# Start and end of a language-model tower kernel rearranged: weights in three transfers, one constant tile, one zeroing on GpSimd, and another order of the last projections and feed-forwards

**Trace summary.** How to read it: one execution, slowest core, us unless ns; L and a number is a source line. 1 busy time by engine, 2 the same in 40 slices (tenths; PEclk the granted TensorE clock), 3 DMA queues, 4 the chain that set the end, 5 groups by cost and what they waited for, 6 DMA issues and landing times.

```text
span 386.2 us, 8637 instructions
## 1 busy us (share of the span) xinstructions
PE 377.4 (98%) x3311; PEld 343.6 (89%) x3311; DVE 285.2 (74%) x579; ACT 194.0 (50%) x376; POOL 84.6 (22%) x134
## 2 busy tenths in 40 slices
PE   7999999999999999999999999999999999999996
PEld 5687888999989999899999999899998999989995
DVE  5878856888658784788748886587847887488674
ACT  3568466635436554445546354365544545463210
POOL 5601220007200180004500072001800013001223
PEclk9999999999999999999999999999999999999999
DMA  6700020002010021001110020100210000100011
GB/s 210 213 5 2 2 58 0 2 2 57 3 56 2 1 59 56 0 2 29 29 56 2 2 56 2 56 0 2 58 54 2 2 2 0 56 0 2 2 56 55
DMA packets 8274, 12.04 MB, mean 31 GB/s; under 512 B 1051, under 2 KB 6961, under 8 KB 8241
## 3 DMA queue, kind: packets, MB, share of 16 engines
q1 hardware_dynamic: 6288, 5.94, 4.7%
q0 software_dynamic: 1536, 4.33, 4.1%
q10 hardware_dynamic: 416, 1.28, 1.0%
HBM read 7.36 MB, written 4.19 MB: 30 GB/s over the span
## 4 chain that ended last, share of the span: by engine, by line
PE 87%; ACT 4%; POOL 2%; DVE 2%; issue 2%; DMA 1%; DVEq 0%; ACTq 0%; SPq 0%
PE ps L385 82%; PE ps L457 3%; PE ps L420 2%; ACT k_group L754 1%; POOL emb L347 1%; POOL emb L311 1%; DMA idx_sb<-in_idx 1%; DVE wts L1037 1%; ACT q_group L754 1%; ACT wo_hi L754 0%; ACT st_hi L754 0%; DVE st L938 0%; ACT y_hi L754 0%; PE ps L425 0%; DVE y_lo L974 0%
## 5 line engine op out<-in xcount | busy, mean ns | idle before, releaser
L1037 DVE TENSOR_TENSOR wts<-ps,cst 128x512 f32<-128x512 f32 x128 | 84.1, 682 | 3.7 <-PE ps L385 3.1
L385 PE MATMUL ps<-wo_hi,at_hi 128*128 128x256 f32 x256 | 73.6, 287 | 0.0
L385 PE MATMUL ps<-wo_lo,at_hi 128*128 128x256 f32 x256 | 72.1, 282 | 0.0
L385 PE MATMUL ps<-wo_hi,at_lo 128*128 128x256 f32 x256 | 71.8, 281 | 0.0
L337 POOL TENSOR_TENSOR ln_ve<-ln_mv,cst 128x2 f32<-128x2 f32 (+1 forms) x33 | 6.6, 199 | 283.5 <-DVE ln_mv L967 263.7
L385 PE MATMUL ps<-wqkv_hi,y_hi 128*128 128x352 f32 x192 | 64.3, 335 | 0.8 <-DVE y_lo L974 0.8
L385 PE MATMUL ps<-wts,V 128*64 128x128 f32 x1024 | 63.0, 276 | 0.0
L385 PE MATMUL ps<-wqkv_lo,y_hi 128*128 128x352 f32 x192 | 61.9, 322 | 0.0
L385 PE MATMUL ps<-wqkv_hi,y_lo 128*128 128x352 f32 x192 | 61.6, 321 | 0.0
L1061 DVE TENSOR_TENSOR at_lo<-ps,at_hi 128x512 fp32r<-128x512 f32 x64 | 43.9, 686 | 23.6 <-ACT at_hi L754 23.4
L763 ACT ACTIVATE V<-ps,ln_rstd 128x352 f32<-128x352 f32 x64 | 35.4, 555 | 48.8 <-PE ps L385 48.7
(11 more groups left out here) (96 smaller groups left out, 608.5 us busy)
## 6 DMA issues: line engine op xcount, KB each, us to landing
out_h<-outb SPq DMA_DIRECT2D x7, 512.0 KB, 2.8
wts<-in_wqkv ACTq DMA_DIRECT2D x1, 1056.0 KB, 5.9
outb<-in_wo SPq DMA_DIRECT2D x1, 1024.0 KB, 8.2
emb<-in_table,idx_cur POOLq DMA_INDIRECT x28, 2.9
raw_ff<-in_wff SPq DMA_DIRECT2D x1, 256.0 KB, 3.0
out_h<-outb SPq DMA_DIRECT2D x1, 256.0 KB, 2.1
out_h<-outb SPq DMA_DIRECT2D x2, 128.0 KB, 1.7
cst<-in_consts ACTq DMA_DIRECT2D x1, 198.5 KB, 2.7
```

What stands on the lines that cost most here:

```text
L385: return nc.tensor.matmul(*args, skip_group_check=True, **kw)
L1037: tt(wts[:, c % 2, g * HG:(g + 1) * HG, :], ps[:, 5 + n % 2, :].rearrange("p (h t) -> p h t", t=P), causal.unsqueeze(1).to_broadcast([P, H ...
```

**Timings so far.**

- median of 3 runs: 387.7 us
- the profiled execution: 388.04 us, span 386.2 us
- TensorE busy: 377.4 us (98%)
- VectorE busy: 285.2 us (74%)
- ScalarE busy: 194.0 us (50%)
- GpSimd busy: 84.6 us (22%)
- granted TensorE clock, mean: 0.998 of full
- chain that ended last: PE 87%, ACT 4%, POOL 2%, DVE 2%, issue 2%, DMA 1%

**Task.**

```python
def attn(query, W_Q, W_K, W_V, W_O):
    q, k = einsum('btd,hdo->btho', query, W_Q), einsum('btd,hdo->btho', query, W_K)
    V = einsum('btd,hde->bthe', query, W_V)
    q, k = tanh(q) * (PI / 4), tanh(k) * (PI / 4)
    heads = cos(q) * cumsum(cos(k) * V, axis=1) + sin(q) * cumsum(sin(k) * V, axis=1)
    denom = cos(q) * cumsum(cos(k), axis=1) + sin(q) * cumsum(sin(k), axis=1) + 1e-6
    return einsum('deh,bthe->btd', W_O, heads / denom)
def ffn(x, W, b, lora_down, lora_up, down_aux, up_aux):
    return x @ W.T + b + x @ (up_aux @ (lora_up @ (lora_down @ down_aux))).T
h = W[x] + 2.0 * einsum('dr,rbs->bsd', lora_B, lora_A[:, x])
h = h + attn(layernorm(h), W_Q, W_K, W_V, W_O)
h = h + ffn(layernorm(h), W, b, lora_down, lora_up, down_aux, up_aux)
```

**Change tried.** The LoRA B rows, until now loaded by a transfer of their own, are 256 more columns of the tile of constants. The weights come by three transfers in place of one; of the three thirds the first (2) is prepared as before, and the other two are centred and split later, after the transposed input of batch 0. GpSimd zeroes q_group in place of VectorE, ahead of its gathers. The low-rank products use another PSUM bank. In the last batch, both remaining output projections run ahead of the feed-forwards, the turned second part has a bank of its own, and VectorE's additions of the feed-forward come after the last low part.

```diff
-N_CONST = C_TILE + C
+C_LORA_B = C_TILE + C
+N_CONST = C_LORA_B + D
...
-        raw_lb, low1, low2, lb2 = (h1[:, 1, i, :] for i in range(4))
+        low1, low2, lb2 = (h1[:, 1, i, :] for i in range(1, 4))
+        raw_lb = cst[:, C_LORA_B:C_LORA_B + D]
...
-            return ps[:, 5, :] if is_end(b) else misc
+            return ps[:, (5, 2, 5)[pair], :] if is_end(b) else misc
...
-            sp.dma_start(raw_lb, lb_t).then_inc(s_lb, 16)
...
             nc.gpsimd.memset(warm[:, :], 1.0).then_inc(s_warm, 1)
+            nc.gpsimd.memset(q_group[:, :, :].bitcast(F32), 0.0).then_inc(s_gzero, 1)
             pool.wait_ge(s_idx, 16)
...
             w_sums(2)
             w_sums(0)
+            keep_warm(1)
             first_turn_a()
-            w_sums(1)
+            keep_warm(1)
             first_lora()
             low_rank(0)
             second_turn_a()
             turn_y(0, b0, 0)
             lora(b0, 1)
             low_rank(1)
-            keep_warm(1)
             qkv(b0, 0)
             turn_y(0, b0, 1)
-            for n in range(1, C):
+            qkv(b0, 1)
+            w_sums(1)
+            for n in range(2, C):
                 qkv(b0, n)
...
             out_proj(e, (C - 2) * PAIRS, (C - 1) * PAIRS)
+            out_proj(e, (C - 1) * PAIRS, C * PAIRS)
+            turn_y(1, e, 1)
             ffn(e, 0)
-            turn_y(1, e, 1)
-            out_proj(e, (C - 1) * PAIRS, C * PAIRS)
+            turn_y(1, e, 2)
             pe.wait_ge(*misc_read.pop())
             ffn(e, 1)
-            turn_y(1, e, 2)
             ffn(e, 2)
...
-            act.dma_start(raw_qkv, wqkv.rearrange("(k p) n -> p k n", p=P)).then_inc(s_wqkv, 16)
+            for j in (2, 0, 1):
+                cols = slice(j * THIRD, (j + 1) * THIRD)
+                act.dma_start(raw_qkv[:, :, cols], wqkv[:, cols].rearrange("(k p) n -> p k n", p=P))\
+                    .then_inc(s_wqkv[j], 16)
...
-            centred_hi(2, 0)
...
+            y_hi(0, y1_hi, b0, 1)
             v_copy(b0, 0)
-            y_hi(0, y1_hi, b0, 1)
             v_copy(b0, 1)
+            centred_hi(2, 0)
+            v_copy(b0, 2)
             centred_hi(3, 1)
-            for n in range(2, C):
-                v_copy(b0, n)
+            v_copy(b0, 3)
...
-            for x in (k_group, q_group):
-                last = nc.vector.memset(x[:, :, :].bitcast(F32), 0.0)
-            last.then_inc(s_gzero, 1)
-            dve.wait_ge(s_lb, 16)
+            nc.vector.memset(k_group[:, :, :].bitcast(F32), 0.0).then_inc(s_gzero, 1)
+            dve.wait_ge(s_cst, 16)
             nc.vector.tensor_scalar(lb2, raw_lb, LORA_SCALE, None, ALU.mult).then_inc(s_lb2, 1)
-            dve.wait_ge(s_cst, 16)
...
             centre(1, 2)
+            centred_lo(1, 2).then_inc(s_wdone, 1)
             first_copies(0)
-            centre(2, 0)
             first_stack()
-            centred_lo(1, 2).then_inc(s_wdone, 1)
             first_copies(1)
             add_lora(b0, 0)
+            norm_sums(0, h1[:, 0, :, :], (s_h1, 1), b0, 0)
             second_stack()
-            norm_stats(0, h1[:, 0, :, :], (s_h1, 1), b0, 0)
             y_lo(0, y1_hi, y1_lo, b0, 0)
+            norm_whole(0, b0, 0)
             add_lora(b0, 1)
             norm_stats(0, h1[:, 0, :, :], (s_h1, 2), b0, 1)
             y_lo(0, y1_hi, y1_lo, b0, 1)
+            centre(2, 0)
             centre(3, 1)
+            a_copies(Batch(1))
             centred_lo(2, 0)
             centred_lo(3, 1).then_inc(s_wdone, 1)
...
             y_lo(1, y2_hi, y2_lo, e, 0)
             add_attention(e, 1)
             norm_stats(1, h2, (s_h2, done(e, 2, 2)), e, 1)
+            add_attention(e, 2)
             y_lo(1, y2_hi, y2_lo, e, 1)
-            add_ffn(e, 0)
-            add_attention(e, 2)
             norm_stats(1, h2, (s_h2, done(e, 2, 3)), e, 2)
             y_lo(1, y2_hi, y2_lo, e, 2)
+            add_ffn(e, 0)
             add_ffn(e, 1)
             add_ffn(e, 2)
```

More of the change, by code:

```diff
@@ L100, in tiles, with tower @@
     return slice(2 * part, 2 * part + 2)
-def tower(nc, idx, table, wqkv, wo, wff, ld_t, lu_t, da, ua_t, lb_t, bias, consts, out):
+def tower(nc, idx, table, wqkv, wo, wff, ld_t, lu_t, da, ua_t, bias, consts, out):
     with ExitStack() as ctx:
@@ L174, in tower @@
         qt_ps, kt_ps = ps[:, 5, :], ps[:, 6, :]
-        low_ps = ps[:, 0, :]
+        low_ps = ps[:, 2, :]
         low_pair = low_ps.rearrange("p (k n) -> p k n", n=D)
         misc = ps[:, 7, :]
-        s_cst, s_idx, s_wqkv, s_wo, s_lb, s_factors, s_ff, s_bias = (
-            sem(n) for n in ("cst_loaded", "idx_loaded", "wqkv_loaded", "wo_loaded", "lora_b_loaded",
+        s_wqkv = [sem(f"wqkv_third{i}_loaded") for i in range(3)]
+        s_cst, s_idx, s_wo, s_factors, s_ff, s_bias = (
+            sem(n) for n in ("cst_loaded", "idx_loaded", "wo_loaded",
                              "low_rank_loaded", "wff_loaded", "bias_loaded"))
@@ L399, in low_rank @@
                     pe.wait_ge(s_factors, 16 * FACTORS)
-                    pe.wait_ge(s_wc, 2)
+                    pe.wait_ge(s_wc, 1)
                     mm(low_ps[0:4, 0:D], raw_ld[0:100, 0:4], raw_da[0:100, :], start=True, stop=True).then_inc(s_low, 1)
@@ L434, in w_sums @@
             def w_sums(j):
-                pe.wait_ge(s_wqkv, 16)
+                pe.wait_ge(s_wqkv[j], 16)
                 for k in range(KD):
@@ L789, in k_groups @@
                 act.wait_ge(s_kmix, done(b, 1, 1))
-                act.wait_ge(s_gzero, 1)
+                act.wait_ge(s_gzero, 2)
                 for g in range(G):
@@ L842, in _ @@
             b0 = Batch(0)
[L843 to L846, removed]
+            for c in range(C - 1):
+                lora_tiles(c)
+            lora_tiles(C - 1).then_inc(s_lbs, 1)
             centred_hi(1, 2)
@@ L958, in norm_stats, with norm_sums @@
             def norm_stats(which, x, ready, b, pair):
+                norm_sums(which, x, ready, b, pair)
+                norm_whole(which, b, pair)
+            def norm_sums(which, x, ready, b, pair):
                 dve.wait_ge(*ready)
@@ L963, in norm_stats, with norm_whole @@
                 last.then_inc(s_stats[which], 1)
+            def norm_whole(which, b, pair):
+                part = tiles(b, pair, which == 1)
                 dve.wait_ge(s_cst, 16)
@@ L1155, in lo @@
                         y_lo(1, y2_hi, y2_lo, prev, pair)
+                if not last and not first:
+                    a_copies(nxt)
                 if not last:
-                    a_copies(nxt)
                     a_to_stack(nxt)
@@ L1263, in constants @@
     import numpy as np
-    a = np.zeros((P, N_CONST), np.float32)
+    a = np.zeros((P, C_LORA_B), np.float32)
     row = np.arange(P)
@@ L1298 @@
         "ua_t": np.asarray(L0_ffn_up_aux).T,
-        "lb_t": np.tile(np.asarray(L0_tok_lora_B).T, (C * COPIES, 1)),
         "bias": np.asarray(L0_ffn_b),
-        "consts": constants(),
+        "consts": np.concatenate([constants(), np.tile(np.asarray(L0_tok_lora_B).T, (C * COPIES, 1))], axis=1),
     }
```

**Effect.** The edit hardly moved the run time (+0.41%).

The changed kernel takes 389.72 us (median of 12 runs, 388.65 to 390.84). In the same rounds the kernel before took 387.79 us. The ratio is 1.0041, with a 95% interval of 1.0022 to 1.006: slower, by about 1.6 us.

What follows compares the result with a forecast made beforehand. TensorE, busy 98% of the span, left only start and end waits to give time. Start 0.1 us worse, end 0.3 better, plus small batch 0 gains: about 0.4 us gained, 387.3 us, range 386.4 to 388.4 us.

Steps and rivals of the forecast that it cites:

- The start is 0 to 0.2 us worse: Start of the kernel: VectorE's two low parts still end at about 20.9 us, so the start loses 0 to 0.2 us.
- Everything ahead of 16.27 us is absorbed by GpSimd's deviation: Start: earlier weights, earlier LoRA rows and shorter VectorE queue gain nothing; ScalarE's first value copy awaits GpSimd until 16.27 us.
- The zeroing on GpSimd: Start: zeroing 2048 elements takes about 1.8 to 2.5 us and fits GpSimd's idle 2.87 us before the first gather.
- The way to a slower kernel that the prediction named: Start: zeroing over 4 us makes gathers and deviations 1.4 us later, 388.8 us; slower by over 0.2% had chance 0.16.
- The end gives 0.3 us: Last batch: projections first let the last feed-forward begin about 0.5 us earlier; 0.3 us gained in all.
- The four additions in a row: End, VectorE: four additions of 0.48 us behind y_lo, so the last ends only about 0.35 us earlier.
- The three close stores: End of the kernel: three stores come close together, named beside the additions in expecting 0.3 us; no size of its own.
- Small gains in waiting of batch 0: Batch 0: small gains in waiting, given no size of their own, within a sum of about 0.4 us gained.

**Why the prediction was wrong.**

**The main cause.** The change made the kernel 1.6 us slower because the preparation of the weights comes later: two of the three thirds are centred and split later, and the column sums of one are taken later. With this alone put back, and the new transfers, the zeroing on GpSimd and the new end kept, the kernel took 387.43 us beside 388.00 us for the kernel before. The changed kernel took 389.72 us beside 387.79 us. It costs in two ways. The first projection that needs these weights waits for VectorE's low parts: 1.38 us later at full clock. And TensorE has its clock at half for some microseconds in most executions: 8 of 12, against 5 of 47 of the kernel before. Those "fallen" executions (mean granted clock 0.996 of full or less) took 390.19 us in the median, the "clean" others 388.77 us.

**"The start is 0 to 0.2 us worse": this step failed.** The prediction ended VectorE's two low parts of the weights, which the next projection needs, at about 20.9 us. With the clock at full they ended at 22.36 us (20.73 us before) and the projection began 1.38 us later, in a run of the changed kernel with more warming matmuls. Two terms were missed:

- VectorE copies the LoRA columns of batch 1 ahead of the low parts now, and those columns come by a gather that lands at about 20.5 us. VectorE stood 1.14 us for it, with ScalarE's first high part ready since 19.29 us. The diff showed the move. The timeline before showed the copy at 20.65 us without a wait, and I didn't ask how much earlier its data had been there. It can't have been much: with the old order and the new transfers, the copy still waited 0.15 us, until 20.43 us. In the trace a low part whose inputs are ready stands behind a copy whose input isn't. The Trainium skill has the rule ("TensorE: Matmul & The Clock Gate", Architectural detail: the array is 16× 32×32, not 1× 128×128): ScalarE and VectorE take their instructions strictly first in, first out. The trace agrees: VectorE stood the 1.14 us although the low part behind the copy could have run.
- ScalarE makes the last third's high part behind a copy of values that itself waits for a projection. With this part ahead of that copy and the LoRA copy back in its place, the low parts ran from 19.06 to 20.87 us and the projection began at 21.16 us. Clean executions then took 387.43, 387.64 and 388.35 us. How the two terms share the 1.38 us is open: with the LoRA copy alone moved back, the clean executions were three, from 387.93 to 388.98 us.

**The clock: not in the prediction at all.** It took TensorE's work as unchanged and so its speed too. In the profiled execution of the changed kernel TensorE stands 1.15 us and 0.39 us between 8.9 and 11.1 us, and the granted clock is 0.50 from about 12.1 to 18.9 us. A matmul of 352 columns takes 0.49 us there and 0.32 us later. The projection of the third tile begins at 20.26 us, against 18.03 us in the run with more warming, whose clock was still full. Part of this is absorbed by the wait for the gather, which is gone at the slow clock, and 1.65 us remain at the projection behind the low parts (24.06 against 22.41 us). The two levels are those that the Trainium skill names ("TensorE: Matmul & The Clock Gate", Part 1, What's actually happening: half rate, 1.2 GHz, and full rate, 2.4 GHz), and the trace agrees, with windows at 0.50 and 1.00.

What exactly makes the clock fall is open. It fell in 3 of 7 executions with more warming, in 5 of 6 with the last third's sums moved early, in 9 of 12 with the LoRA copy moved back, in 9 of 12 with the high part moved ahead as well, and in 3 of 11 with the whole preparation put back. So only the whole order of before brought it towards the rate of before (5 of 47), and no single gap accounts for it. Filling the gap with the column sums, in place of one warming call, left 5 of 6 fallen, so a lack of matmuls there isn't all of it. Whether the earlier weights raise the rate a little, 3 of 11 is too few to tell. That a fall costs time is shown within single kernels: 390.19 against 388.77 us in the changed one, 390.29 against 387.64 us in the one with both orders mended. It can also cost nothing, where a wait for the gather hides it: with the last third's sums early, three fallen executions took 388.68 to 389.03 us and the clean one 388.77 us. That the late preparation makes them frequent is shown by the counts: 34 of 49 over all kernels that have it, whole or mended in one or two places, against 3 of 11 with everything but it and 10 of 69 over all kernels without it.

**"Everything ahead of 16.27 us is absorbed by GpSimd's deviation": missed, at little cost at full clock.** ScalarE now makes the high part y_hi of the second half ahead of its first copy of values, and y_hi waits for a transposition by TensorE. At full clock, in the run with more warming, y_hi began at 16.35 us and the copy at 16.84 us; the second copy, with no y_hi ahead of it any more, began at 17.42 us, against 17.52 us before. At half clock y_hi began at 18.18 us and the first copy at 18.67 us, though the deviation was ready at 16.17 us as before. So TensorE, and no longer GpSimd, set the pace.

**The zeroing on GpSimd: right.** It was sized at 1.8 to 2.5 us and took 1.81 us, ended at 2.79 us and delayed no gather. The way to a slower kernel that the prediction named, over 4 us of zeroing, did not happen. The first gather began 0.39 us later, at 4.30 us, because the indices landed later. With the preparation put back it began at 4.39 us and the kernel took 387.43 us, so that this costs nothing.

**"The end gives 0.3 us": right in the mechanism, undersized.** The last batch's projections were put ahead of its feed-forwards. This alone, on the kernel before, took 387.43 us, ratio 0.9983 [0.9969, 0.9996]. Its clean executions took 0.66 us less. The second feed-forward covers the last high part and some of the low part, as foreseen, and the last feed-forward began 0.74 us earlier (counted from the four transpositions), not 0.5 us. The four additions in a row were counted as four times 0.48 us and as a brake. They took 1.65 us, and the last ended 0.5 us behind the last matmul, as before. The three close stores didn't hold one another up: from the end of the last addition to the end of the span it is 2.5 us, against 2.4 us before.

**"Small gains in waiting of batch 0", about 0.2 us in the sum: no row had shown them.** With the new start but the old preparation, clean executions took 387.24 us in the median, and with the old start 387.33 us, so at most about 0.1 us is left for them.

**What to carry to other kernels.**

When an operation is moved forward in an engine's order, ask when its data arrive, not only when it ran. One that ran without a wait may have had its data for a long time or for a moment, and everything ready behind it will stand until they come. Moving preparation work at a thin start can also change how often the clock falls, and putting the matmuls alone back needn't mend it, so compare the granted clock by windows of a microsecond and over many executions: one profile can't tell a kernel that falls in two executions of three from one that falls in one of ten.

**What the runs showed that I had not expected.**

The clock fell behind short pauses: 1.15 and 0.39 us in the changed kernel, and 0.39 and 0.38 us, with smaller ones between, in the kernel with the last third's sums moved early. But pauses as short don't always bring it down. With the LoRA copy and the high part both moved, the profiled execution had pauses of 0.82, 0.39, 0.38 and 0.96 us and kept 1.00 throughout, and so did the kernel before with 0.85 us at 6.4 us and 0.76 us at 17.5 us. So the pauses seen here don't tell by themselves which execution falls.

Mending these two waits, with the new end in place, brought the clean executions down to 387.43 to 388.35 us, which is the range of the kernel before (387.58 to 388.33 us), and left the median at 390.09 us, because 9 of 12 executions ran with a fallen clock for a while. Here what the faster order gave was less than what the clock took.
